# Low-part pass of a split-precision product as two 64-row tiles side by side, in a fused language-model layer

## The diff under test

Of each pair of chunks, the pass with `contl` is made once, after both passes with `conth`: two matmuls with 64 rows each, one on partitions 0 to 63 into `Y[0]`, one on partitions 64 to 127 into `Y[1]`. For that the odd chunks of `we1` have their low part on partitions 0 to 63 and their high part on 64 to 127. The product of the two low parts is no longer computed. One more setup instruction is counted in `late`, and the lists of all engines are placed anew.

```diff
+        FOLDED, CONSTS, LATE1 = 9, 9, 5
+        LATE = 19
...
-                for dst, src in ((we1, we1raw), (rw1, rw1raw)):
-                    dve.tensor_tensor(dst[M:2 * M], src[M:2 * M], dst[M:2 * M].bitcast(F32), ALU.subtract).then_inc(late, 1)
+                for r in range(2):
+                    rows = slice((1 - r) * M, (2 - r) * M)
+                    raw, high = (t.rearrange("p (n r k) -> p r n k", r=2, k=P)[rows, r] for t in (we1raw, we1[:, :]))
+                    dve.tensor_tensor(high, raw, high.bitcast(F32), ALU.subtract).then_inc(late, 1)
+                dve.tensor_tensor(rw1[M:2 * M], rw1raw[M:2 * M], rw1[M:2 * M].bitcast(F32), ALU.subtract).then_inc(late, 1)
...
-                w = we1[:, ch * P:(ch + 1) * P]
-                mm(Y[ch % 2][:], w, conth[:], start=True, stop=False)
-                mm(Y[ch % 2][:], w, contl[:], start=False, stop=True).then_inc(w1_t.sem, 1)
+                mm(Y[ch % 2][:], we1[:, ch * P:(ch + 1) * P], conth[:], start=True, stop=False)
+                if ch % 2:
+                    for k in range(2):
+                        rows = slice(k * M, (k + 1) * M)
+                        w = slice((ch - 1 + k) * P, (ch + k) * P)
+                        mm(Y[k][:], we1[rows, w], contl[rows], start=False, stop=True).then_inc(w1_t.sem, 1)
```

The steady list of TensorE, up to where it is the same again:

```diff
-                "x_exp0 x_exp1 t_y0 x_exp2 x_exp3 c_us0 x_sec0 x_sec1 t_y1 x_exp4 x_exp5 c_us1 x_exp6 x_exp7 c_int0 "
-                "c_head0 c_head1 x_sec2 x_exp8 x_exp9 c_us2 c_head2 x_sec3 x_exp10 x_exp11 c_us3 c_head3 c_head4 "
-                "c_head5 c_head6 c_head7 x_sec4 c_int1 c_head8 c_head9 c_head10 c_head11 c_head12 c_head13 c_head14 "
-                "c_head15 x_sec5 c_int2 c_head16 c_head17 c_head18 c_head19 c_head20 c_head21 c_head22 c_head23 "
-                "x_exp12 x_exp13 c_int3 c_head24 c_head25 c_head26 c_head27 c_head28 c_head29 c_head30 c_head31 h_eT "
+                "x_exp0 x_exp1 t_y0 x_exp2 x_exp3 c_us0 t_y1 x_exp4 x_exp5 x_sec0 x_sec1 c_us1 x_exp6 x_exp7 c_int0 "
+                "c_head0 c_head1 x_sec2 x_exp8 x_exp9 c_us2 x_sec3 c_head2 c_head3 c_head4 c_head5 c_head6 c_head7 "
+                "x_exp10 x_exp11 c_us3 c_int1 c_head8 c_head9 c_head10 c_head11 c_head12 x_sec4 c_head13 c_head14 "
+                "c_head15 x_exp12 x_exp13 c_int2 c_head16 c_head17 c_head18 c_head19 c_head20 c_head21 c_head22 "
+                "c_head23 x_sec5 c_int3 c_head24 c_head25 c_head26 c_head27 c_head28 c_head29 c_head30 c_head31 h_eT "
                 "t_xnT x_exp14 x_exp15 h_proj0 f_enc0 f_enc1 h_proj1 f_enc2 f_enc3 h_proj2 f_s2c h_proj3 x_sec6 "
```

More of the change, by code:

```diff
@@ L298, in tower @@
             "dve": order(
[3 rows of a table removed]
-                "f_gate h_fi c_norm h_q f_gT h_F h_m h_dcin x_dec0 h_G h_ex c_hoT0 c_hoT1 x_dec1"),
[3 rows of a table added]
+                "f_gate h_fi h_q f_gT c_norm h_F x_dec0 h_m h_dcin h_G h_ex c_hoT0 c_hoT1 x_dec1"),
             "act": order(
                 "c_exp0 c_exp1 c_exp2 c_num0 c_num1 c_exp3 c_num2 c_num3 h_eT t_xnT0 t_xnT1 f_enc0 h_proj0 h_proj1 "
[2 rows of a table removed]
[2 rows of a table added]
             "pool": order(
-                "l_st c_mask0 c_mask1 c_bd1 c_qd c_mask2 l_gain c_bd2 c_bd3 c_bd4 c_bd5 c_mask3 c_bd6 c_bd7 t_st h_st "
-                "c_norm g_rows h_vh h_wv"),
+                "c_mask0 c_mask1 l_st c_bd1 c_qd c_mask2 l_gain c_bd2 c_bd3 c_mask3 c_bd4 c_bd5 c_bd6 c_bd7 t_st "
+                "c_norm h_st g_rows h_vh h_wv"),
             "sync": order(
-                "c_gw0 c_gw1 c_dr l_store f_gs f_gates h_gd h_dw"),
+                "c_gw0 c_dr c_gw1 l_store f_gs f_gates h_gd h_dw"),
         }
@@ L325, in tower @@
                 "c_head26@0 c_head27@0 c_head28@0 c_head29@0 c_head30@0 c_head31@0 h_proj0@1 h_proj1@1 h_proj2@1 "
[1 row of a table removed]
[1 row of a table added]
                 "c_us1@1 t_y1@0 c_us2@1 c_int0@1 c_head0@1 c_head1@1 c_head2@1 c_head3@1 c_head4@1 c_head5@1 "
[15 rows of a table removed]
-            "dve": placed(
[12 rows of a table removed]
-            "act": placed(
[11 rows of a table removed]
-            "pool": placed(
[5 rows of a table removed]
[15 rows of a table added]
+            "dve": placed(
[12 rows of a table added]
+            "act": placed(
[11 rows of a table added]
+            "pool": placed(
[5 rows of a table added]
                 "h_wv@3"),
             "sync": placed(
-                "h_dw@0 h_gd@0 w_experts@0 c_dr@0 c_gw0@0 c_gw1@0 h_gd@1 c_gw0@1 h_dw@1 c_gw1@1 c_dr@1 f_gs@0 "
-                "f_gates@0 h_gd@2 h_dw@2 c_gw0@2 c_dr@2 c_gw1@2 f_gs@1 f_gates@1 h_gd@3 h_dw@3"),
+                "h_gd@0 h_dw@0 w_experts@0 c_gw0@0 c_dr@0 c_gw1@0 h_gd@1 c_gw0@1 c_gw1@1 h_dw@1 c_dr@1 f_gs@0 "
+                "f_gates@0 h_gd@2 c_gw0@2 c_gw1@2 h_dw@2 c_dr@2 f_gs@1 f_gates@1 h_gd@3 h_dw@3"),
         }
@@ L411, in tower @@
             "act": placed(
[2 rows of a table removed]
[2 rows of a table added]
                 "x_c2s2@29 x_c2s3@29 c_hoT0@31 c_hoT1@31 x_dec0@29 x_dec1@29 t_xnT0@31 t_xnT1@31 f_enc0@31 "
[1 row of a table removed]
[1 row of a table added]
                 "x_dec0@30 x_dec1@30 x_out@31 x_c2s0@31 x_c2s1@31 x_c2s2@31 x_c2s3@31 x_dec0@31 x_dec1@31"),
             "pool": placed(
-                "l_st@28 c_mask0@31 c_mask1@31 c_qd@31 c_mask2@31 c_bd1@31 l_gain@28 c_bd2@31 c_bd3@31 c_mask3@31 "
-                "c_bd4@31 c_bd5@31 c_bd6@31 c_bd7@31 t_st@30 c_norm@31 l_st@29 l_gain@29 t_st@31 l_st@30 l_gain@30 "
-                "l_st@31 l_gain@31"),
+                "c_mask0@31 c_qd@31 c_mask1@31 c_mask2@31 l_st@28 c_bd1@31 l_gain@28 c_bd2@31 c_bd3@31 c_bd4@31 "
+                "c_mask3@31 c_bd5@31 c_bd6@31 c_bd7@31 t_st@30 c_norm@31 l_st@29 l_gain@29 t_st@31 l_st@30 "
+                "l_gain@30 l_st@31 l_gain@31"),
             "sync": placed(
-                "c_gw0@31 c_gw1@31 c_dr@31 f_gs@30 l_store@28 f_gates@30 l_store@29 f_gs@31 f_gates@31 l_store@30 "
+                "c_gw0@31 c_dr@31 c_gw1@31 l_store@28 f_gs@30 f_gates@30 l_store@29 f_gs@31 f_gates@31 l_store@30 "
                 "l_store@31"),
@@ L446, in tower @@
         LOADED = 16 * NLOADS
-        FOLDED, CONSTS, LATE1 = 9, 9, 4
-        LATE = 18
+        FOLDED, CONSTS, LATE1 = 9, 9, 5
+        LATE = 19
         block = ctx.enter_context(nc.Block())
```

## The computation

```python
spikes_enc = sigmoid(inputs_embeds @ enc_W + enc_b)
cont = spikes_enc.reshape(b * s, H) @ s2c_W + s2c_b          # 64 wide
logits = tanh(cont @ rW1 + rb1) @ rW2 + rb2
...
gates = (one_hot(topi, E) * w[..., None]).sum(1)             # top 2 of 8
h = relu(einsum('nm,emh->enh', cont, We1) + be1[:, None, :]) # 64 -> 8 x 256
expert_out = einsum('enh,ehm->enm', h, We2) + be2[:, None, :]
output_flat = einsum('enm,ne->nm', expert_out, gates)
spikes_moe = sigmoid(output_flat @ c2s_W + c2s_b)
decoded = sigmoid(spikes_moe @ dec_W + dec_b)
return layernorm(decoded)
```

## Where the time went without the edit

| what | value |
|---|---|
| time, median of 3 | 2129.37 us (2128.61 to 2130.55) |
| profiled execution, its own time | 2124.78 us |
| its span | 2122.6 us |
| TensorE matmul busy | 2031.1 us (96%) |
| VectorE busy | 1673.3 us (79%) |
| GpSimd busy | 1056.4 us (50%) |
| ScalarE busy | 960.8 us (45%) |
| mean granted TensorE clock | 0.983 |

### Profiler output for the unedited kernel

The page is one execution under the profiler, slowest core; times in us unless marked ns, Lnnn a source line. Parts: engine busy times, 40 slices in busy tenths (PEclk is TensorE's granted clock), DMA queues, the critical chain, the costliest instruction groups (busy, mean ns, idle before and its releaser), DMA issues.

```text
span 2122.6 us, 41936 instructions
## 1 busy us (share of the span) xinstructions
PE 2031.1 (96%) x14243; PEld 1361.7 (64%) x14243; DVE 1673.3 (79%) x4723; ACT 960.8 (45%) x2561; POOL 1056.4 (50%) x1166
## 2 busy tenths in 40 slices
PE   5789999999999999999999999999999999999996
PEld 3457666566666666766666666666666666676553
DVE  5567888888888888888888888888888888888754
ACT  2534445454444445444544444444544454454321
POOL 5553545644545654454564444565445456544412
PEclk8799999999999999999999999999999999999998
DMA  5121122222112222212222211222221222221111
GB/s 128 41 81 56 40 72 86 86 76 72 60 51 86 86 86 76 71 34 78 86 86 76 81 61 44 83 86 86 76 71 41 71 86 86 76 86 49 33 60 60
DMA packets 78276, 151.29 MB, mean 71 GB/s; under 512 B 11624, under 2 KB 62576, under 8 KB 73840
## 3 DMA queue, kind: packets, MB, share of 16 engines
q1 hardware_dynamic: 73968, 140.22, 21.2%
q0 software_dynamic: 4096, 8.40, 1.6%
HBM read 122.38 MB, written 26.21 MB: 70 GB/s over the span
## 4 chain that ended last, share of the span: by engine, by line
PE 74%; POOL 8%; issue 6%; DVE 4%; ACT 4%; DMA 4%; SPq 0%; POOLq 0%; DVEq 0%; ACTq 0%
PE Y L1437 10%; PE Y L1421 8%; PE X L273 6%; PE X L275 6%; PE X L274 6%; PE X L1381 5%; PE Y L1409 5%; PE X L1340 4%; PE Y L1410 4%; PE X L1357 3%; ACT hid L775 3%; PE X L1330 3%; POOL W L616 2%; POOL cbd L629 2%; DMA W<-gd 2%
## 5 line engine op out<-in xcount | busy, mean ns | idle before, releaser
L1154 DVE SCALAR_TENSOR_TENSOR hid<-Y,be1n,gb 128x512 f32<-128x512 f32 x512 | 368.5, 747 | 69.3 <-PE Y L1410 62.3
L732 ACT ACTIVATE W<-W,acol 128x64 f32<-128x64 f32 x1024 | 255.0, 334 | 259.4 <-POOL W L616 259.3
L582 POOL TENSOR_TENSOR rs<-vareps,mhalf 128x4 f32<-128x4 f32 x32 | 32.3, 1008 | 594.7 <-DVE vareps L912 594.7
L1421 PE MATMUL Y<-hid,we 128*64 128x512 f32 x1024 | 268.8, 612 | 1.5 <-DVE hid L1154 1.5
L1437 PE MATMUL Y<-decw,hid 128*128 128x256 f32 x1024 | 237.3, 385 | 4.8 <-ACT hid L775 1.5
L1409 PE MATMUL Y<-conth,we 128*128 128x512 f32 x512 | 233.8, 457 | 5.0 <-DVE hid L1154 3.2
L1437 PEld LDWEIGHTS Y<-decw,hid 128*128 128x128 f32 x1024 | 189.5, 190 | 37.3 <-ACT hid L775 13.4
L1410 PE MATMUL Y<-contl,we 128*128 128x512 f32 x512 | 202.3, 395 | 0.0
L629 POOL TENSOR_TENSOR cbd<-cst,blockmask 128x264 f32<-128x264 f32 x224 | 192.4, 881 | 4.9 <-DVE cst L1005 4.4
L1340 PEld LDWEIGHTS X<-vh,W 128*64 128x64 f32 x4096 | 147.2, 139 | 47.6 <-issue 26.0
L616 POOL TENSOR_TENSOR W<-W,future 128x512 f32<-128x512 f32 x128 | 163.7, 1288 | 16.7 <-DMA W<-gd 16.6
(11 more groups left out here) (239 smaller groups left out, 4593.4 us busy)
## 6 DMA issues: line engine op xcount, KB each, us to landing
gb<-gs SPq DMA_DIRECT2D x32, 2048.0 KB, 7.2
W<-gd SPq DMA_DIRECT2D x128, 256.0 KB, 3.8
out<-z SPq DMA_DIRECT2D x32, 512.0 KB, 2.9
gdec<-dec SPq DMA_DIRECT2D x32, 256.0 KB, 3.2
decT<-gdec SPq DMA_DIRECT2D x32, 256.0 KB, 4.2
e<-in_emb,idxs POOLq DMA_INDIRECT x128, 2.7
W<-in_we SPq DMA_DIRECT2D x2, 512.0 KB
gb<-in_wall SPq DMA_DIRECT2D x1, 784.0 KB
```

What stands on the lines that cost most here:

```text
L732: ins = act.activation(W[:, c, h * L:(h + 1) * L], W[:, c, h * L:(h + 1) * L], ACT.Exp, bias=acol[:, c, h:h + 1], scale=-1.0)
L1154: dve.scalar_tensor_tensor(out=hid[:, ch % 4, :], in0=Y[ch % 2][:], scalar=be1n[:, ch:ch + 1], in1=gb[:, ch // 2, :], op0=ALU.max, op1=ALU ...
L1421: mm(Y[2][x:x + M, :], we2[:, ch, :], hid[:, ch % 4, :], start=ch == 1, stop=j == NCH // 2 - 1).then_inc(w2_t.sem, 1)
```

## Forecast, written ahead of the run

TensorE was taken to bound the kernel: 1.6 + 0.4 - 1.84 = +0.16 us a step, about 5 us in all, plus a few us of waiting on `hid`, gave 2135 us, range 2080 to 2155 us.

## Measured

Change in run time: +3.3%.

| what | before | after |
|---|---|---|
| time, median | 2129.15 us | 2202.06 us (2193.87 to 2205.5) |
| ratio | | 1.0334 (95% interval 1.0313 to 1.0355) |
| profiled execution, its own time | 2124.78 us | 2193.87 us |
| its span | 2122.6 us | 2192.1 us |
| mean granted TensorE clock | 0.983 | 0.974 |

What follows compares the result with a forecast made beforehand.

Steps and rivals of the forecast that it cites:

- TensorE sets the pace: In a steady step of 62.76 us, TensorE's matmuls are busy 62.38 us, so its gains or losses count some 32 times.
- The two tiles run side by side: Passes with `contl`: two become one, so eight passes of 0.23 us a step go, 1.84 us.
- Entering the new shape costs about 0.2 us: The new low pass enters a 64*128 shape in each pair: 8 x 0.2 = 1.6 us a step added.
- The rival: Entering a shape that splits only rows is free: 59 us go, about 2070 us; chance of faster 0.39.
- Leaving it costs 0.2 us: After pairs 0/1 and 14/15 a 128*128 part follows: 2 x 0.2 = 0.4 us a step; free after six pairs.
- The even bank: Complete only with the odd one, 0.4 us later; a few us allowed for TensorE waiting on `hid`.
- The whole pass costs about 5 us: Sum for the new pass: 1.6 + 0.4 - 1.84 = +0.16 us a step, about 5 us in all, before waiting.
- The new lists keep the number of shape changes: The lists move parts but keep the number of shape changes elsewhere, so they were given nothing.
- The range: Forecast time of the changed kernel: 2135 us, with a range of 2080 to 2155 us.

## Looking back

### Why the prediction was wrong

The kernel became 73 us slower (2129.15 to 2202.06 us, ratio 1.0334), against 2135 us forecast and a range up to 2155.

**Main cause.** The new lists, not the matmuls. With the old passes on the new lists the kernel takes 2184.14 us against 2128.32 us, 56 us slower. Within them one part matters most in the changed kernel, by the run that put it back. VectorE's norm of the batch before now stands behind `c_p0` and `c_u1` (two parts of the recurrence), right ahead of expert chunk 4, and the pow that it needs stands behind two masks on GpSimd. VectorE comes late to chunks 4 and 5, and TensorE waits for their `hid` ahead of chunks 6 and 7: all its waits for `hid` at the expert passes come to 43.7 us, where they were 3.2 us. Putting just the norm and its pow back in the changed kernel brings 2202.06 down to 2162.04 us, 40 of the 73 us. Up to 15 us of that is the clock: seven of the waits, 1.48 to 2.79 us long, are followed by stretches at 1.2 GHz, 30.7 us in all in the 28 steady steps, and with the norm back there is no such stretch in them. TensorE's waits in this part of a step do not vanish with it, as about 1 us a step is now spent on another result of VectorE; what goes is above all the longest of them. The place of the norm costs this much only together with the other new lists: moved in the same way in the kernel before, it cost 10 us (2139.46 us), and there its instructions also became 2 us a step shorter, as GpSimd was mostly idle beside them.

Point by point:

- *TensorE sets the pace, and what it gains or loses counts in each step.* Right as far as it went. But VectorE was busy for only 83% of a step of the kernel before, and its busy time in 28 steps hardly changed (1441 to 1446 us), and still it became the one waited for, by where its work stands and not by how much it is.
- *The two tiles run side by side and save 0.23 us a pair of passes.* Right. The two passes with `contl` take 0.42 us together, with the change of shape in it, and the group's busy time falls from 202.3 to 130.3 us.
- *Entering the new shape costs about 0.2 us.* Right: 0.42 - 0.23 = 0.19 us, so that a pair takes 0.89 instead of 0.93 us. The rival, an entry that is free and a time of 2070 us, did not come.
- *Leaving it costs 0.2 us where a 128\*128 part follows.* Right: `t_y0` behind the first pair takes 1.93 us in the chain instead of 1.73, the first pass of the projection behind the last pair 0.43 instead of 0.23. The Trainium skill, TensorEngine Tiling (Array Packing), Key Properties, says that changing the tiling mode drains TensorE; the trace agrees, with about 0.2 us at either end.
- *The even bank (that of the first chunk of a pair) is ready 0.4 us later, and that costs a few us.* The mechanism was right, its size too small. With 0.23 us of this lateness alone, on passes of full rows and old lists, the kernel lost 16 us (2144.54 us).
- *The whole pass costs about 5 us and a few us of waiting.* This step failed too: with the new pass on the old lists the kernel took 2167.86 us, 40 us more. The term that was too small is the waiting. In each steady step the first pass of chunk 7 and that of chunk 9 start only 0.05 us after VectorE is done with the bank that they write, and about 0.3 us later each than a pass that waits for nothing: 17 of the 30.4 us that the steady steps lost. Most of the loss stands as busy time in the trace (22.6 us), since the record of the pass before covers part of the wait. The time at 1.2 GHz also grew in every part of the execution (68.3 against 54.6 us up to the second batch's decoder, 10.2 against 3.4 in the steady steps, 26.2 against 15.7 after them); half of the growth, 15.5 us, is the most that it can have cost.
- *The new lists keep the number of shape changes, so they are given nothing.* This is the step that failed most, by 56 us. The count was right: with the old passes a steady step has 29 changes of shape with the old lists as with the new. But the lists were judged by TensorE's shapes alone. VectorE's list is placed anew as well, and in the whole diff the move of the norm, 3.4 us of VectorE's time in a step, to right ahead of chunk 4 could be read.
- *The range.* It left 20 us on the slow side, though no row bounded what waiting for VectorE in every step could cost.

The parts do not add: 56 us for the lists and 40 us for the pass make 96, and both together cost 73. Once TensorE waits ahead of chunk 6 in every step, 0.4 us that the pass delays before it are partly hidden in that wait; this is read from the sums, and no run shows it by itself.

What stays open: with the norm back 33 us are left, and the largest wait of TensorE in that trace, 28.9 us, is for VectorE's `cst` ahead of the recurrence's part `c_us1`; `c_p0` and `c_u1` now stand behind the norm. An order of VectorE that serves both was not tried. Nor were the other moves in the lists, of any engine, tried one by one; the lists ahead of the steady steps alone hold about 6 of their 56 us (with the old passes on the new lists the steady steps begin at 272.2 instead of 266.4 us).

### What to carry to other kernels

When a diff changes a pass and also re-places all the lists, cost the lists of the engines that feed the bounding one, in the stretch where the bounding engine has the least work between giving a buffer away and wanting it back. Ask of each part that moved ahead of such a hand-over how long it is and what it waits for itself. A tile trick that makes two results ready together, later than the first was before, is paid by whoever takes the first. Two 64-row tiles in the middle of 128-row work save 0.23 us here, and the change of shape takes 0.19 us of that back, with 0.2 us more where 128-row work follows. And a rise of busy time is no proof that the engine did more: where records overlap, look at when a pass starts against the release that it needs.

### What the runs showed of the hardware

- The same VectorE instruction on 128x256 float32 in place, with two per-partition scalars, takes 0.4 us alone and up to 1.36 us where GpSimd works beside it. The groups by shape, of the kernel before with only the norm moved:

```profile
L1184 DVE TENSOR_SCALAR z<-z,mvf,rs 128x256 f32<-128x256 f32 x128 | 47.9, 438 | 1.1 <-POOL rs L646 1.1
```

and of the changed kernel:

```profile
L1187 DVE TENSOR_SCALAR z<-z,mvf,rs 128x256 f32<-128x256 f32 x128 | 95.2, 803 | 2.3 <-POOL rs L646 2.3
```

The mean is 438 ns against 803 ns (882 ns in the kernel before), and single ones take up to 1.36 us beside a GpSimd operation of 1.3 us. The Trainium skill, SBUF — State Buffer, section Who interferes with whom, says that an instruction of this kind (`tensor_scalar`) can enter a mode that takes the port pair which VectorE shares with GpSimd, and that whoever issues first then holds the pair for its whole instruction; the durations agree with that.

- With the norm back in the changed kernel, a wait of TensorE of up to 1.1 us in each of 28 steps never lowered the granted clock. That is no safe length: in the kernel before with only the norm moved, idle times of 0.71 and 0.97 us within 2 us were followed by 3.4 us at 1.2 GHz. Of eleven waits of 1.48 to 2.79 us in the steady steps of the changed kernel, seven were followed by 3.4 or 6.8 us at 1.2 GHz, and one of 2.26 us made its step 3.5 us longer than the median one. Putting the norm back cut 10.5 us of waiting and 20.1 us of busy time, at most 15.4 us of it by the clock.
